# A Mamba-like layer on eight cores: banks and engine orders at the end of the last block

### Which function is being tuned?

```python
# x: (16, 2048, 1024); D_INNER = D_STATE = DT_RANK = 2048
def attn(x):
    u, z = split(x @ W_in.T, 2)
    u = silu(conv1d(u, conv_w, width=3) + conv_b)
    delta = softplus(u @ W_dt.T)
    dA = exp(delta @ A.T);  dBu = (delta @ B_proj.T) * u        # A = -exp(A_proj)
    xs[t] = dA[t] * xs[t-1] + dBu[t];  ds[t] = ds[t-1] + u[t] * xs[t]
    y = (xs @ C_proj) * z * ds
    return y @ W_out.T
x = x + layernorm(attn(layernorm(x)))
x = x + layernorm(layernorm(x) @ W[idx] + b[idx])               # idx: argmax(logits + gumbel(u))
```

### What was edited?

In the last block wo quarters 0 to 3 use bank pairs 0, 2, 4, 0, and ff quarters use 2, 4, 0, 2. TensorE runs wo 0, 1 and 2 before the first transposes. VectorE, ScalarE and GpSimd take the same operations in another order, and the last sum and its store are cut into halves of 512 columns. The other seven blocks are as before.

```diff
--- before.py
+++ after.py
@@ -81,11 +81,11 @@
 
 
 def wo_bank(it, g):
-    return 2 if it == NIT - 1 and g % 2 == 1 else 0
-
-
-def ff_bank(it):
-    return 4 if it == NIT - 1 else 0
+    return (0, 2, 4, 0)[g] if it == NIT - 1 else 0
+
+
+def ff_bank(it, g):
+    return (2, 4, 0, 2)[g] if it == NIT - 1 else 0
 
 
 U_BANK = [2, 4, 6]
@@ -318,8 +318,8 @@
                 else:
                     if g == 0:
                         e.wait_ge(a_ff, 8 * it)
-                    if g >= 2:
-                        e.wait_ge(v_h, 2 * (4 * it + g - 1))
+                    if g == 3:
+                        e.wait_ge(v_h, 2 * (4 * it + 1))
                 if it == 0 and g == 0:
                     e.wait_ge(wo_in, 256)
                 if it == NIT - 1 and g == 1:
@@ -349,11 +349,15 @@
 
             def ff_tile(it, g):
                 c = 4 * it + g
-                b = ff_bank(it)
+                b = ff_bank(it, g)
                 e.wait_ge(v_th, c + 1)
                 if it < NIT - 1 and g == 0:
                     e.wait_ge(v_h, 2 * (4 * it + 4))
-                if g >= 1:
+                elif it == NIT - 1 and g < 3:
+                    e.wait_ge(v_h, 2 * (4 * it + (2, 3, 4)[g]))
+                if it == NIT - 1 and g == 3:
+                    e.wait_ge(a_ff, 2 * (4 * it + 1))
+                elif it < NIT - 1 and g >= 1:
                     e.wait_ge(a_ff, 2 * c)
                 if c == 0:
                     e.wait_ge(wf_in, 128)
@@ -476,13 +480,13 @@
             last = NIT - 1
             wo_tile(last, 0)
             wo_tile(last, 1)
+            wo_tile(last, 2)
             h_tile(last, 0)
-            wo_tile(last, 2)
+            wo_tile(last, 3)
+            h_tile(last, 1)
             ff_tile(last, 0)
-            h_tile(last, 1)
-            wo_tile(last, 3)
+            h_tile(last, 2)
             ff_tile(last, 1)
-            h_tile(last, 2)
             ff_tile(last, 2)
             h_tile(last, 3)
             ff_tile(last, 3)
@@ -724,25 +728,29 @@
             h_stats(last, 0)
             wo_stats(last, 1)
             h_sum(last, 1)
-            h_turned(last, 0)
             h_stats(last, 1)
             wo_stats(last, 2)
+            h_turned(last, 0)
             h_sum(last, 2)
+            h_stats(last, 2)
+            wo_stats(last, 3)
             h_turned(last, 1)
-            h_stats(last, 2)
-            ff_stats(last, 0)
-            wo_stats(last, 3)
             h_sum(last, 3)
             h_stats(last, 3)
+            h_turned(last, 2)
+            ff_stats(last, 0)
+            ff_stats(last, 1)
             o_sum(last, 0)
-            h_turned(last, 2)
-            ff_stats(last, 1)
-            o_sum(last, 1)
             h_turned(last, 3)
             ff_stats(last, 2)
+            o_sum(last, 1)
+            ff_stats(last, 3)
             o_sum(last, 2)
-            ff_stats(last, 3)
-            o_sum(last, 3)
+            for hf in range(2):
+                a = slot(h, 3, DM)[:, hf * 512:(hf + 1) * 512]
+                e.wait_ge(a_ff, 8 * last + 7 + hf)
+                e.tensor_tensor(a, a, slot(ffs, 1, DM)[:, hf * 512:(hf + 1) * 512],
+                                op=ALU.add).then_inc(v_o, 1)
 
         @block.scalar
         def _(e):
@@ -870,8 +878,8 @@
             h_norm(last, 0)
             h_norm(last, 1)
             h_norm(last, 2)
+            h_norm(last, 3)
             ff_norm(last, 0)
-            h_norm(last, 3)
             ff_norm(last, 1)
             ff_norm(last, 2)
             ff_norm(last, 3)
@@ -975,18 +983,11 @@
                     norm(1, x_ord(it + 1, 3))
 
             c = 4 * (NIT - 1)
-            norm(2, c)
-            norm(3, c)
-            norm(2, c + 1)
-            norm(3, c + 1)
-            norm(2, c + 2)
-            norm(3, c + 2)
-            ff_consts(c)
-            norm(2, c + 3)
-            norm(3, c + 3)
-            ff_consts(c + 1)
-            ff_consts(c + 2)
-            ff_consts(c + 3)
+            for g in range(4):
+                norm(2, c + g)
+                norm(3, c + g)
+            for g in range(4):
+                ff_consts(c + g)
 
         @block.sync
         def _(e):
@@ -1072,9 +1073,13 @@
                         if i == 72:
                             e.wait_ge(o_out, 64 * it)
                         load_h(it, (i - 72) // 2)
-            for g in range(4):
+            for g in range(3):
                 store_o(NIT - 1, g)
-            e.wait_ge(o_out, 64 * NIT)
+            for hf in range(2):
+                e.wait_ge(v_o, 4 * NIT + hf)
+                e.dma_start(oout[1, L - 128:L, hf * 512:(hf + 1) * 512],
+                            slot(h, 3, DM)[:, hf * 512:(hf + 1) * 512]).then_inc(o_out, 16)
+            e.wait_ge(o_out, 64 * NIT + 16)
 
     return nc
```

### What did one profiled run look like?

One profiled execution on the slowest core, in us unless ns is written; L12 is line 12 of the kernel. 1 busy time (PEld: TensorE's weight loads), 2 busy tenths in 40 slices (PEclk: granted clock), 3 DMA queues, 4 the chain that ended last, 5 costly groups with the idle time before them and its releaser, 6 DMA issues.

```text
span 2790.5 us, 37725 instructions; the slowest of 8 cores (2770.6 to 2790.5 us)
## 1 busy us (share of the span) xinstructions
PE 2634.7 (94%) x13384; PEld 1292.0 (46%) x13384; DVE 1228.7 (44%) x1833; ACT 600.7 (22%) x846; POOL 406.8 (15%) x867
## 2 busy tenths in 40 slices
PE   5798999999977999999999999999999999999996
PEld 4243464444633445444464445544455444644442
DVE  5036361563613545346361653536444463525524
ACT  5322133101430003310133001420024100331001
POOL 2112231221211100011010110111010110101102
PEclk9899999999988999999999999999999999999998
DMA  9999998999699563354624545255533545235430
GB/s 162 212 236 218 191 200 169 241 206 203 128 158 206 188 196 104 108 181 151 196 84 136 175 158 174 84 159 169 186 114 107 168 160 189 94 121 168 150 113 31
DMA packets 119286, 446.05 MB, mean 160 GB/s; under 512 B 14018, under 2 KB 14018, under 8 KB 116672
## 3 DMA queue, kind: packets, MB, share of 16 engines
q1 hardware_dynamic: 95152, 352.92, 39.1%
q0 software_dynamic: 23952, 90.71, 21.8%
HBM read 487.62 MB, written 58.72 MB: 196 GB/s over the span
## 4 chain that ended last, share of the span: by engine, by line
PE 85%; DMA 7%; DVE 3%; issue 1%; another core or an unknown queue 1%; ACT 1%; POOL 1%; SPq 0%; DVEq 0%; ACTq 0%; POOLq 0%
PE ps L452 15%; PE ps L413 14%; PE ps L439 14%; PE ps L429 14%; PE ps L462 8%; PE ps L331 8%; PE ps L395 7%; PE ps L363 4%; DMA wr<-s_w 2%; DMA ffs<-wst 2%; DMA wr<-wst 2%; DMA xh<-x 1%; DVE xs L515 1%; DVE xs L682 1%
## 5 line engine op out<-in xcount | busy, mean ns | idle before, releaser
L413 PE MATMUL ps<-ud,wr 128*128 128x512 bf16 x2048 | 466.2, 385 | 61.4 <-DMA wr<-s_w 28.1
L429 PE MATMUL ps<-dy,wr 128*128 128x512 bf16 x2048 | 466.6, 381 | 19.1 <-DMA wr<-s_w 10.2
L439 PE MATMUL ps<-dy,wr 128*128 128x512 bf16 x2048 | 466.6, 381 | 6.7 <-DMA wr<-s_w 6.7
L452 PE MATMUL ps<-xh,wr 128*128 128x512 bf16 x2048 | 459.5, 379 | 6.8 <-POOL xh L934 6.7
L413 PEld LDWEIGHTS ps<-ud,wr 128*128 128x128 bf16 x2048 | 200.9, 99 | 309.2 <-issue 86.0
L429 PEld LDWEIGHTS ps<-dy,wr 128*128 128x128 bf16 x2048 | 201.0, 98 | 264.7 <-issue 26.3
L439 PEld LDWEIGHTS ps<-dy,wr 128*128 128x128 bf16 x2048 | 201.2, 98 | 251.6 <-issue 12.6
L452 PEld LDWEIGHTS ps<-xh,wr 128*128 128x128 bf16 x2048 | 198.8, 98 | 245.5 <-issue 11.0
L673 DVE TENSOR_TENSOR db<-ps,ud 128x512 f32<-128x512 f32 x128 | 88.2, 689 | 487.2 <-PE ps L439 487.2
L395 PE MATMUL ps<-xnT,wr 128*128 128x258 bf16 x2048 | 235.4, 274 | 1.3 <-ACT xnT L772 1.3
L462 PE MATMUL ps<-xnT,wr 128*128 128x512 bf16 x1024 | 234.0, 380 | 0.0
(11 more groups left out here) (92 smaller groups left out, 1823.9 us busy)
## 6 DMA issues: line engine op xcount, KB each, us to landing
wr<-s_w SPq DMA_DIRECT2D x488, 512.0 KB, 3.9
wr<-wst POOLq DMA_DIRECT2D x136, 512.0 KB, 13.9
s_w<-wr SPq DMA_DIRECT2D x56, 512.0 KB, 13.1
h<-x SPq DMA_DIRECT2D x32, 512.0 KB, 5.7
o<-h SPq DMA_DIRECT2D x32, 512.0 KB, 5.6
x<-x SPq DMA_DIRECT2D x26, 512.0 KB, 5.1
s_w<-wst POOLq DMA_DIRECT2D x24, 512.0 KB, 15.6
h<-wst SPq DMA_DIRECT2D x11, 1024.0 KB, 20.8
```

The lines of the kernel that those rows point to most:

```text
L413: i = e.matmul(bank(DT_BANK[m % 4]), wt(n, k), mt(ud, k), start=(k == 0), stop=(k == 15))
L429: i = e.matmul(bank(A_BANK[m % 3]), wt(n, k), mt(dy, k), start=(k == 0), stop=(k == 15))
L439: i = e.matmul(bank(B_BANK[m % 3]), wt(n, k), mt(dy, k), start=(k == 0), stop=(k == 15))
L452: i = e.matmul(bank(C_BANK[m % 3]), wt(n, k), mt(xh, k), start=(k == 0), stop=(k == 15))
```

### How long did it take before?

| | us |
|---|---|
| median of 3 runs | 2776.87 (2776.63 to 2779.95) |
| the profiled execution: span of its slowest core (core 3) | 2790.5 |
| spans of the other cores in it | 2770.6 to 2783.2 |
| PE busy in that span | 2634.7 (94%) |
| DVE, ACT, POOL busy | 1228.7, 600.7, 406.8 |
| first wo matmul of the last block to the end, core 3 | 78.7 |
| PE busy from 2711.7 us to the end, core 3 | 51.5 |
| granted TensorE clock, whole span, core 3 | 0.980 |

### Faster or slower?

The edit saved 0.68% of the run time.

The changed kernel takes 2759.81 us (median of 5; the four runs that are compared lie between 2753.12 and 2760.53). The kernel before has a median of 2779.95 us in the same comparison, and its compared runs took 2776.63, 2779.95 and 2776.87 us. The medians are over five executions each, of which one of the changed kernel and two of the kernel before were slow; the ratio compares the others alone. The ratio is 0.9932, 95% interval 0.9916 to 0.9948: faster by 0.7%, 18.9 us of 2779.95 (14.5 to 23.4).

The account below looks back on a forecast made before the run. The last block's end was taken as a chain of TensorE alternating with VectorE, GpSimd and ScalarE. TensorE ending 21.9 us earlier plus 0.7 us from the tail made 22.6, taken as 22 us: 2755 us, range 2751 to 2760.

Parts of the forecast that it names:

- The wait of 2.27 us: TensorE idle before the last block's first transposes; counted among the waits caused by tiles sharing one pair of banks.
- TensorE's part: Last block's matmuls: projection 4 x 6.9 us, feed-forward tiles 3.9 us each, transposes 4 x 0.45 us: 45 us.
- its one wait: Before the last feed-forward tile: about 1 us, as the copy of its transposed input stands behind other VectorE work.
- The prediction's end of TensorE: TensorE's last matmul in the last block: near 2758 us, not 2779.9, so 21.9 us earlier.
- The clock: TensorE in the last block: gaps too short for the clock to fall as after 7.88 us; tiles at full clock.
- The prediction's other side: Clock at half from fourth projection quarter: some 24 us of matmuls double, end near 2779 us; no separate chance given.
- The tail: Behind TensorE's last matmul: 10.6 us of statistics, constants, scaling, sum and store, shortened by about 0.7 us.
- the halved sum and store: Last output sum and its store at the kernel's end: halving them takes off about 0.7 us.
- the 22.6 us that the prediction added up: Whole end of the last block: 21.9 us from TensorE plus 0.7 us from the tail, taken as 22 us.

### Why the prediction missed, and what it had right

**The main cause of the gain is that each feed-forward result got a free pair of banks, together with the orders that use it.** In the kernel before all four results shared one pair. TensorE waited for ScalarE to empty it, 0.58, 7.88 and 6.00 us on the profiled core, and its clock fell in the long waits. With the whole change the end of the last block went from 78.5 to 57.7 us (mean of 8 cores), and the kernel to a ratio of 0.9932 (0.9916 to 0.9948). With the results spread over three pairs and the old orders, the end was 68.6 us, 9.9 us less. With the new orders alone, one pair of banks for all four results, it was 83.6 us, 5 us more than before. So the gain of 20.8 us is not a sum of two parts: the projection run back to back frees work for TensorE only where a result has a bank to go to, and without one it turns two long waits into three. On top of the spread banks the orders bring about another 11 us. Two waits go, 2.27 us before the first transposes and 3.74 us before the third tile, with the low clock behind them, and the tail behind the last matmul is 1.0 us shorter. The wait of 2.27 us had nothing to do with the one pair of banks, among whose waits the prediction counted it: it stood there with the spread banks too, and the row of before puts it to ScalarE's `hn`.

**TensorE's part: the sum was right, the reason for its one wait was not.** The prediction's end of TensorE came out 46.2 us behind the first projection matmul. Measured: 46.4 us on every core. The prediction kept one wait of about 1 us before the last tile, for the copy of its transposed input that stands behind other VectorE work. The wait is 1.12 us, but the copy waits for its own transposes on TensorE. It begins 0.18 us behind their end, right after an output sum. With the spread banks and the old orders it begins as long behind them, though VectorE stood idle for 1.50 us before it, and the tile waits the same 1.12 us. That the size fits is luck: moving VectorE's sum would not shorten this wait.

**The clock: right that it stays up.** The prediction's other side, a clock at half from the fourth projection quarter on and all of the gain lost, did not come: the granted clock was 1.00 to the last matmul. That the low clock came from the idle time was shown by filling the idle time before the last two tiles of the old kernel with matmuls that nobody reads: on the core where no other fall of the clock came in, they fell from 6.07 and 6.42 to 3.61 us each and the end became 5.2 us shorter, while the waits stayed. So about 5 of the 21.6 us of TensorE's part are clock, the rest waiting. The Trainium skill, "TensorE: Matmul & The Clock Gate", section "What's actually happening", says that the chip sets this clock by how busy TensorE has been of late. The traces agree: the same tile takes 6.42 us behind idle time and 3.61 us behind matmuls.

**The tail: this step failed.** The prediction took the 10.6 us behind the last matmul as one path of statistics, constants, scaling, sum and store. It took off 0.7 us for the halved sum and store and counted nothing for the new VectorE order, so 9.9 us. It was 11.35 us. The path was wrong: the end of the program does not follow the sum and the store. It follows GpSimd, whose closing DRAIN takes 6.93 us from the issue of its last constant on; the end is 6.94 us behind the end of that constant on every core of every kernel measured here. Us behind TensorE's last matmul, on 8 cores each:

| | before | changed | last sum and store whole again | third quarter's sum held back |
|---|---|---|---|---|
| GpSimd's last constant ends | 3.59 | 4.40 | 4.40 | 3.59 |
| VectorE's last sum ends | 6.5 | 6.8 | 7.3 | 6.2 |
| SyncE's wait for the stores is over | 9.3 to 9.4 | 9.0 to 9.3 | 10.1 | 9.0 to 9.4 |
| end | 10.54 | 11.35 | 11.35 | 10.54 |

- The halves bring nothing. They end the sum 0.53 us earlier and the wait for the stores 0.7 us or more, and the end was the same with the last sum and store whole again (57.7 to 57.8 us), as GpSimd was done at the same time.
- The new VectorE order puts the third quarter's sum right behind the last statistics, so it runs while GpSimd makes the constants. GpSimd's first addition then took 1.04 us and not 0.22. With that sum held back until the constants were made, the addition took 0.22 us again and the end became 0.8 us shorter. The Trainium skill, "SBUF — State Buffer", section "SBUF: two separate sides", says that a VectorE operation with two inputs in SBUF and a GpSimd operation that reads SBUF share a port pair that one of them holds for its whole instruction. This case agrees: the addition ended 0.08 us after the sum did. The overlap was there to be seen in the trace of before, where the same addition took 1.04 us once, beside an output sum ahead of a copy.

Together these are 1.5 us of the 1.8 us between the 22.6 us that the prediction added up and the 20.8 us that the end gave on the mean of the cores; another 0.2 us is TensorE's part.

**The time and its range.** The forecast was 2755 us, 22 us off 2776.87. Measured were 2759.81 us, at the edge of the range of 2751 to 2760; the ratio taken of the 2779.95 us of before gives 2761 us, beyond it. Of the 4.9 us between 2754.87 and 2759.81, 1.2 us is the gain that was counted too high and 3.1 us is the other starting value (2779.95 and not 2776.87 us for the same kernel). The rest is within the spread that lies ahead of the changed code: between cores of one execution the end starts at 2690.5 to 2711.8 us before and at 2684.8 to 2700.6 after, and the compared runs of the changed kernel lie between 2753.12 and 2760.53 us. A range of 9 us was little for a maximum over eight such cores.

### What carries over to other kernels?

Where a chain at the end of a program alternates between engines, count the buffers between them before reordering: a reordering that runs independent work first pays only when each result has a place to go, and alone it can cost (here +5 us, with the buffers −20.8 us). Read the tail operation by operation, and keep VectorE sums of two SBUF operands away from the small GpSimd operations that the tail waits for. And find out which engine the end of the program follows before shortening anything there: here it was GpSimd's last operation, 6.94 us before the end, so work taken off the last sum and store was worth nothing, and 0.8 us taken off GpSimd's constants was worth 0.8 us.

### What did the runs show of the hardware that was not expected?

- An idle time of 2.27 us can be enough to lower TensorE's clock. Behind it, 32 matmuls of 512 columns took 7.07 us on six cores of the kernel before and 8.6 to 8.8 us on two; with the results spread over three pairs of banks and the old orders it was 8.6 to 8.8 us on seven of eight cores, with the filled idle time on five of the six cores that ran the rest at full speed. So the same wait costs 0 or 1.7 us, and it differs from execution to execution. None of the kernels with the new orders has this wait, and in all 32 of their core traces that projection quarter runs at full speed. The prediction counted the low clock only behind the two long waits. This is core 1 of the kernel before, where the granted clock is 1.00 up to 2707.1 us and 0.62 on average from there to 2710.0 us, a mixture of its two levels, 2.4 GHz (1.00) and 1.2 GHz (0.50):

```profile
2706.75 0.61 PE L345 MATMUL ps<-ident,hn 128*128 128x128 bf16 x8 [2.27 <-ACT hn L788]
2707.19 8.76 PE L331 MATMUL ps<-wo_sb,dy 128*128 128x512 bf16 x32
```

- A GpSimd addition or multiplication on one element per partition took 1.03 to 1.05 us whenever it began while VectorE added 1024 columns of two SBUF tensors (112 times over all traces), and 0.19 to 0.26 us otherwise. VectorE's sum of one SBUF and one PSUM operand (1.41 us for two) did not slow a GpSimd operation that began with it, which took 0.26 us as elsewhere.
- GpSimd's DRAIN at the end of the program took 6.93 us in all 56 core traces of the seven kernels, and the span ended 0.23 us behind it each time, while SyncE had seen its stores land 1.1 to 2.4 us before the end. What fills the 6.93 us isn't shown by the profile and stays open; the DRAIN at the start of the program takes 0.17 us on the same engine. Moving GpSimd's last operation forward by more than the 0.8 us was not tested. An estimate from the 1.1 to 1.5 us that SyncE was done ahead of the end, when the third quarter's sum was held back, is that about 1 us more could go before the stores set the end.
